# Attention scores from plain fp32 keys and zero-padded queries in place of fourfold split operands

## The edit

Keys are kept as one plain fp32 tile of 128 x 256 per attention: one product with the weights as they are, and one copy on ScalarE. Queries are one product too; VectorE multiplies it with a pattern of the scale and zeros into 4 blocks (2 in layer 2), so that in each block only one head of every 32 rows is not zero. A score product takes 32 rows of the keys and 32 rows of one block, in fp32. The steps that widened the weights are gone. The products that add the length mask take 32 rows of their operands where they took 128. Which engine makes the second copy of a group is now a letter per group (KEPT1, KEPT3). The last attention bias has a buffer of its own and is loaded with the others. The strings that place the steps (FILLS1, FILLS3), some orders of steps and the durations of the plan's model are new, so the number of filler products between steps is new too.

```diff
 def background(s):
 
     first = s == 0
-    return ["find_rows", "turn C CT"] + ["widen l0c"] * first + ["project k l0c", "project v l0c", "load_mask"] \
-        + ["widen l1c" if first else "widen l1s"] + ["project k l1c", "project v l1c"] \
-        + ["l2_ln_base", "apply l2_ln_base", "turn CM CMT"] + ["widen l2a"] * first \
-        + ["project k l2a", "project v l2a"] + ["widen l3c" if first else "widen l3s"] \
+    return ["find_rows", "turn C CT", "project k l0c", "project v l0c", "load_mask", "project k l1c", "project v l1c"] \
+        + ["l2_ln_base", "apply l2_ln_base", "turn CM CMT", "project k l2a", "project v l2a"] \
         + ["masks3", "mod", "mod_out"] * first
...
+KEPT1 = "ADAADDADDDAADDAAAADADDDDDDADDADAAADD"
+KEPT3 = "DADDDDDD"
...
-        wide = {(a, x): sb(f"wide_{x}_{a.name}", [P, 4 * P]) for a in attentions if a not in SAME_PLACE
-                for x in ("q" if a is L2A else "kq")}
-        wide[L2A, "k"] = wide[L1C, "k"]
-        wide |= {(a, x): wide[b, x] for a, b in SAME_PLACE.items() for x in "kq"}
-        whole = [sb(f"whole{s}", [P, 4, P]) for s in range(TILES)]
...
-        x_keys = sb("x_keys", [P, 4, S])
-        stacked_k = {a: sb(f"stacked_k_{a.name}", [P, 4, S]) for a in (L0C, L1C, L2A)} \
-            | {a: x_keys for a in (L0S, L1S, L3S)}
-        stacked_q_buffers = [[sb(f"stacked_q{s}{i}", [P, 4, P]) for i in range(2)] for s in range(TILES)]
+        q_scales = {(a.blocks, a.scale): sb(f"q_scales{i}", [P, a.blocks]) for i, a in enumerate((L0S, L1S, L2A))}
+        qk_biases = sb("qk_biases", [P, len(BIASED)])
+        x_keys = sb("x_keys", [P, S])
+        keys = {a: sb(f"keys_{a.name}", [P, S]) for a in context_attentions} | {a: x_keys for a in (L0S, L1S, L3S)}
+        query_buffers = [[sb(f"queries{s}{i}", [P, 4, P]) for i in range(2)] for s in range(TILES)]
-        stacked_q = {(a, s): stacked_q_buffers[s][i] for a, i in turns.items() for s in range(TILES)}
+        queries = {(a, s): query_buffers[s][i] for a, i in turns.items() for s in range(TILES)}
...
-            for i, s in ((1, 0), (1, 1), (0, 0)):
+            for i, s in ((1, 0), (1, 1), (0, 0), (0, 1)):
                 load(f"bias{i}{s}", pair_bias[i, s][:, :, :], t[f"bias{i}"][:, s])
-
-            sp.wait_ge(signals[1]["max_ready"], 2 * PLAN1.base[PLAN1.jobs.index((L1C, 0)) + 1])
...
-                if a.lengths is not None:
-                    for u, v, i, j in a.group(m):
-                        h = 32 * j + i
-                        pe.matmul(scores[:, bank + u, v * S:v * S + seen], ident16[:, h:h + 1].to_broadcast([P, P]),
-                                  length_mask[a.lengths][:, 0:seen], start=(v == 0), stop=False,
-                                  skip_group_check=True)
-                    if masked:
-                        for u in range(2):
-                            pe.matmul(scores[:, bank + u, :].rearrange("p (v k) -> p v k", v=2)[:, :, seen - P:seen],
-                                      ident16[:, :], diagonal[:, :].unsqueeze(1).to_broadcast([P, 2, P]),
-                                      start=False, stop=False, skip_group_check=True)
+                if a is L0S:
+                    for u in range(2):
+                        pe.matmul(scores[:, bank + u, :].rearrange("p (v k) -> p v k", v=2)[:, :, seen - P:seen],
+                                  ident16[:, :], diagonal[:, :].unsqueeze(1).to_broadcast([P, 2, P]),
+                                  start=True, stop=False, skip_group_check=True)
                 elif masked:
                     for u in range(2):
                         pe.matmul(scores[:, bank + u, :].rearrange("p (v k) -> p v k", v=2), ident16[:, :],
                                   target[:, s, :].unsqueeze(1).to_broadcast([P, 2, S]),
                                   start=True, stop=False, skip_group_check=True)
-                for v in range(2):
-                    for u, vv, i, j in a.group(m):
-                        if vv != v:
-                            continue
-                        at = a.tall * i
-                        last = pe.matmul(scores[:, bank + u, v * S:v * S + seen],
-                                         stacked_q[a, s][at:at + a.tall, j, :].bitcast(F32R),
-                                         stacked_k[a][at:at + a.tall, j, 0:seen].bitcast(F32R),
-                                         start=not (masked or a.lengths is not None), stop=True,
-                                         skip_group_check=True)
+                by_tile = sorted(a.group(m), key=lambda place: place[1])
+                if a.lengths is not None:
+                    for u, v, i, j in by_tile:
+                        rows_of = slice(ROW_TILE * i, ROW_TILE * (i + 1))
+                        h = ROW_TILE * i + j
+                        pe.matmul(scores[:, bank + u, v * S:v * S + seen],
+                                  ident16[rows_of, h:h + 1].to_broadcast([ROW_TILE, P]),
+                                  length_mask[a.lengths][rows_of, 0:seen], start=(v == 0 and not masked), stop=False,
+                                  skip_group_check=True)
+                for u, v, i, j in by_tile:
+                    rows_of = slice(ROW_TILE * i, ROW_TILE * (i + 1))
+                    last = pe.matmul(scores[:, bank + u, v * S:v * S + seen], queries[a, s][rows_of, j, :],
+                                     keys[a][rows_of, 0:seen], start=(v == 0 and not masked and a.lengths is None),
+                                     stop=True, skip_group_check=True)
                 last.then_inc(sig["scores_ready"], 1)
...
-                elif w == "project" and st.operand:
-                    x = st.args[0]
-                    src = source(a) if x == "k" else feat["XT"]
-                    src = own_xt[:, :] if a is L3S and x == "q" else tile(src, s)
-                    for j in range(4):
-                        last = product(j * P, P, wide[a, x][:, j * P:(j + 1) * P], src)
+                elif st.of_k:
+                    last = product(0, P, weight(a.layer, f"k{a.n}"), tile(source(a), s))
+                elif st.of_q:
+                    last = product(0, P, weight(a.layer, f"q{a.n}"), own_xt[:, :] if a is L3S else tile(feat["XT"], s))
                 elif w == "project":
                     last = product(0, P, tile(source(a), s), weight(a.layer, f"v{a.n}"))
                 elif w == "lengths":
 
-                    for j in range(4):
-                        last = product(0, S, q_row0[:, j, :].bitcast(F32R), stacked_k[a][:, j, :].bitcast(F32R),
...
-                if st.upper:
-
-                    act.wait_ge(sig[f"product_ready{st.lane}"], st.product)
-                    act.activation(upper[st.lane][:, :, :].rearrange("p j k -> p (j k)").bitcast(F32R), src[:, :], ACT.Copy)\
-                        .then_inc(sig[f"upper_ready{st.lane}"], 1)
-                    return
-                if w not in ON_ACT:
+                if not st.on_act:
                     return
                 act.wait_ge(sig[f"product_ready{st.lane}"], st.product)
-                if w == "spread":
+                if st.of_k and a.biased_qkv:
+                    need("cols")
+                    last = act.activation(tile(keys[a], s), src[:, 0:P], ACT.Identity, bias=qk_bias(a, "k"))
+                elif st.of_k:
+                    last = act.activation(tile(keys[a], s), src[:, 0:P], ACT.Copy)
...
-                    if plan.jobs[n][0].bias is not None:
+                    if not plan.kept_by_dve[plan.base[n] + m]:
...
-            def operand(a, st):
-
-                s, lane, x = st.tile, st.lane, st.args[0]
-                need("pieces")
-                if st.upper:
-                    dve.wait_ge(sig[f"upper_ready{st.lane}"], st.upper)
-                    src = step_bank(st).rearrange("p (j k) -> p j k", j=4)
+            def place_queries(a, st):
+
+                out = queries[a, 0 if a is L3S else st.tile][:, 0:a.blocks, :]
+                product = step_bank(st)[:, 0:P].unsqueeze(1).to_broadcast([P, a.blocks, P])
+                scales = q_scales[a.blocks, a.scale][:, :].unsqueeze(2).to_broadcast([P, a.blocks, P])
+                if a.biased_qkv:
+                    need("cols")
+                    last = dve.scalar_tensor_tensor(out, product, qk_bias(a, "q"), scales, op0=ALU.add, op1=ALU.mult)
                 else:
-                    bias = bias_wide[:, BIASED.index(f"{a.layer}_b{x}{a.n}"), :].unsqueeze(2).to_broadcast([P, 4, P])
-                    src = whole[lane][:, :, :]
-                    read_early(dve.tensor_tensor(src, step_bank(st).rearrange("p (j k) -> p j k", j=4), bias, ALU.add), st)
-                    link(dve.tensor_copy(upper[lane][:, :, :].bitcast(F32R), src))
-                if x == "k":
-                    out = stacked_k[a][:, :, s * P:(s + 1) * P]
-                else:
-                    out = stacked_q[a, 0 if a is L3S else s][:, :, :]
```

(119 more changed lines are left out.)

43 lines of the change are left out of this document (16 added, 27 removed), and 6 rows, old and new, of the table FILLS1.

## The computation

```python
def mha(q_in, k_in, v_in, wq, bq, wk, bk, wv, bv, mask, bias, H):   # the form of all seven
    q, k, v = heads(q_in @ wq + bq), heads(k_in @ wk + bk), heads(v_in @ wv + bv)
    attn = einsum("bhqd,bhkd->bhqk", q, k) * scale      # biases, masks differ by layer
    attn = softmax(where(mask, -inf, attn + bias))
    return einsum("bhqk,bhkd->bhqd", attn, v)
# layer 0 (no biases): lengths = sum(energy[:, :, 0, :] != 0); keys at or past the length are masked
x = layer0(x, ctx)        # l0s self, causal; l0c cross; layer norms; one hidden layer
x = layer1(x, ctx)        # l1s self and l1c cross, each with an added bias of 16 x 256 x 256
x = layer2(x, ctx)        # l2a cross; then s = silu(s @ A.T) + u_t over the 256 tokens
x = layer3(x, ctx)        # l3s self, l3c cross, gelu layer
```

## Baseline

| | us |
|---|---|
| median of 3 runs | 287.71 (286.92 to 288.34) |
| the profiled execution | 287.16 |
| span of its slowest core (core 3) | 285.3, granted clock 0.952 |
| spans of the eight cores | 277.6 to 285.3 |
| PE busy | 238.9 (84%), of it 57.9 in products on the filler into `turned` |
| DVE busy | 177.3 (62%) |
| ACT busy | 152.6 (53%) |
| chain that ended last, by engine | PE 41%, DVE 29%, ACT 18%, issue 7% |

### Profiler output for the unedited kernel

The page is one execution under the profiler, slowest core; times in us unless marked ns, Lnnn a source line. Parts: engine busy times, 40 slices in busy tenths (PEclk is TensorE's granted clock), DMA queues, the critical chain, the costliest instruction groups (busy, mean ns, idle before and its releaser), DMA issues.

```text
span 285.3 us, 5733 instructions; the slowest of 8 cores (277.6 to 285.3 us)
## 1 busy us (share of the span) xinstructions
PE 238.9 (84%) x2020; PEld 157.4 (55%) x2020; DVE 177.3 (62%) x616; ACT 152.6 (53%) x527; POOL 20.8 (7%) x60
## 2 busy tenths in 40 slices
PE   5988869898879878788898888977879996997993
PEld 2556548555646645646565454653649755653542
DVE  1365968878889688786666827667350276646632
ACT  2226646315667458458788861364427838526731
POOL 7000010011101101100000204110110000010011
PEclk9999977999999999995999999999598998899999
DMA  6999995000000000700000000000000000000000
GB/s 124 174 326 282 347 334 204 2 0 0 3 0 3 2 0 0 291 7 2 1 2 1 2 0 1 2 1 2 1 0 2 0 2 0 3 0 1 2 0 17
DMA packets 3921, 15.32 MB, mean 54 GB/s; under 512 B 944, under 2 KB 2608, under 8 KB 2992
## 3 DMA queue, kind: packets, MB, share of 16 engines
q1 hardware_dynamic: 3888, 14.90, 17.4%
HBM read 14.83 MB, written 0.07 MB: 52 GB/s over the span
## 4 chain that ended last, share of the span: by engine, by line
PE 41%; DVE 29%; ACT 18%; issue 7%; DMA 2%; POOL 1%; SPq 0%; POOLq 0%; DVEq 0%; ACTq 0%
ACT probs L1124 12%; PE turned L860 8%; PE chain_ps L899 7%; PE scores L899 6%; PE mixed L880 5%; DVE probs L1226 4%; DVE minus_max_raw L1231 3%; PE turned L790 3%; PE scores L842 3%; ACT probs_t L1137 2%; DVE whole L1307 2%; ACT upper L1152 2%; DVE stacked_q L1314 2%; PE scores L1018 2%; PE turned L1020 2%
## 5 line engine op out<-in xcount | busy, mean ns | idle before, releaser
L1124 ACT ACTIVATE probs<-probs,minus_max 128x256 f32<-128x256 f32 x96 | 47.7, 497 | 22.1 <-DVE minus_max L1226 17.4
L790 PE MATMUL turned<-filler 128*128 128x512 bf16 x218 | 57.9, 392 | 1.3 <-POOL filler L756 1.3
L860 PE MATMUL turned<-ident,probs 128*128 128x128 f32 x336 | 51.1, 294 | 6.6 <-ACT probs L1124 6.6
L1124 ACT ACTIVATE probs<-scores,minus_max 128x256 f32<-128x256 f32 (+1 forms) x80 | 35.2, 461 | 31.8 <-DVE minus_max L1235 22.5
L860 PEld LDWEIGHTS turned<-ident,probs 128*128 128x128 f32 x336 | 38.7, 148 | 18.5 <-ACT probs L1124 12.9
L1137 ACT ACTIVATE probs_t<-turned 128x512 f32<-128x512 f32 (+1 forms) x60 | 33.2, 577 | 10.8 <-PE turned L860 10.6
L790 PEld LDWEIGHTS turned<-filler 128*128 128x128 bf16 x218 | 20.2, 101 | 21.2 <-issue 4.5
L1226 DVE CUSTOM_DVE_ANT_0 probs<-scores,bias 128x256 f32<-128x256 f32 x64 | 23.7, 419 | 9.3 <-PE scores L842 9.2
L1247 DVE COPY probs_t<-turned 128x512 f32<-128x512 f32 (+1 forms) x28 | 18.2, 650 | 15.6 <-PE turned L860 15.3
L779 POOL TENSOR_TENSOR variance<-moments,eps 128x1 f32<-128x1 f32 x21 | 4.1, 194 | 259.2 <-DVE moments L1262 259.2
L1231 DVE TENSOR_REDUCE minus_max_raw<-scores 128x2 f32<-128x512 f32 (+1 forms) x32 | 19.8, 618 | 3.6 <-PE scores L842 3.6
(11 more groups left out here) (259 smaller groups left out, 388.3 us busy)
## 6 DMA issues: line engine op xcount, KB each, us to landing
bias<-in_bias SPq DMA_DIRECT2D x4, 2048.0 KB, 25.6
w_l<-in_w_l SPq DMA_DIRECT2D x2, 1024.0 KB, 15.2
rows<-in_rows SPq DMA_DIRECT2D x1, 1728.0 KB, 15.9
rows<-in_rows SPq DMA_DIRECT2D x1, 448.0 KB, 7.1
w_l<-in_w_l SPq DMA_DIRECT2D x1, 384.0 KB, 16.3
w_l<-in_w_l SPq DMA_DIRECT2D x1, 320.0 KB, 4.8
w_l<-in_w_l SPq DMA_DIRECT2D x1, 192.0 KB, 4.4
w<-in_w SPq DMA_DIRECT2D x1, 192.0 KB, 17.1
```

The costliest lines, as they stand in the source:

```text
L790: pe.matmul(out, filler[:, 0:P], filler[:, :], start=True, stop=True)
L860: last = pe.transpose(turned[:, half, q * S + c * P:q * S + (c + 1) * P], probs[gi % 2][:, 2 * half + q, c * P:(c + 1) * P], ident[:, :])
L1124: last = act.activation(probs[gi % 2][:, pos, 0:seen], src, ACT.Exp, bias=minus_max[:, gi % 2, pos:pos + 1], scale=-1.0 if a.added else 1. ...
```

## A guess before measuring

The prediction took a chain passing from engine to engine, not one full engine, to bound the kernel. A 27 us gain less 10 us price is 17 us, less 4 for other waits, giving about 275 us, range 265 to 288.

## Measured

New time over old: 0.9428, so faster.

| | us |
|---|---|
| median after (4 runs) | 272.44 (270.70 to 274.28) |
| median before, same chips (4 runs) | 288.02 (286.92 to 288.62) |
| ratio | 0.9428, 95% interval 0.9361 to 0.9496 |
| the profiled execution | 270.70 |
| span of its slowest core (core 7) | 268.9, granted clock 0.947 |

The kernel is 15.6 us (5.7%) faster. The page of after: busy time by engine, and the chain by engine and by line.

A forecast was written before the change was run, and what follows sets the result against it.

The forecast's parts named there:

- Some 18 of 26 key and query tiles on the chain, 1.5 us saved on each, 27 us: Making of key and query tiles: about 1.5 us saved on each of 26, some 18 on the path, 27 us.
- The first scores gain most, about 6 us: Before the first scores several operand steps stand in series, so about 6 of the 27 us are gained there.
- VectorE loses some 30 us, and the attentions are less held up: VectorE, busy 32.47 of 40 us from 60 to 100 us, loses some 30 us in all; attentions there wait less.
- The two row tiles (groups of 32 rows of the array) that the four products of a group use overlap: Score products on TensorE: a group's two row tiles overlap, so four fp32 products take about 0.9 us, not 1.8 in series.
- The rival, that they do not overlap: Score products: each group costs 1.3 us more, 57 us in all, half seen, about 292 us; slower was given 0.15.
- One reading under this step: Score products of before: four in rounded fp32 of 256 columns were taken to follow one another in 0.43 us.
- 20 us of TensorE more, half of it seen: 10 us: Score products in fp32: 0.45 us more for each of 44 groups, 20 us of TensorE, about half seen, 10 us.
- 4 us taken off for other waits: Whole kernel: 4 us taken off the 17 us gain for other waits that then end last.

## Afterwards

### Why the prediction was right

The kernel went from 288.0 to 272.4 us; the forecast was 275, with 265 to 288.

**The main cause.** The change shortened the steps that make keys and queries, and paid for it with longer score products. With the score products of the new kernel put into rounded fp32, and otherwise the same work in the same order, it took 258.5 us. So the shorter steps and the new schedule are worth 29.5 us, the fp32 score products cost 14.0, and 15.6 remain. With four products for one and one more pass over 128 x 512 elements in each of the 26 steps, the kernel took 294.9 us, 22.5 more: the length of these steps carries the gain.

**Some 18 of 26 key and query tiles on the chain, 1.5 us saved on each, 27 us.** A key tile without a bias went from about 2.5 us to 0.78, a query tile to 1.28: 1.7 and 1.3 us less. Tiles with a bias saved more (a query tile went from 3.03 to 1.18 us), so the average is nearer 1.7 than 1.5. The 33 us put back into these steps cost 22.5, a share of 0.68, which is what 18 of 26 (0.69) stands for. 29.5 us were measured for all but the price, of which about 4.5 us belong to something that the forecast had left out: which engine makes the second copy of each group. With those copies where they had been the kernel took 277.0 us. About 25 us are left for the operand steps and the rest: the new order, fewer fillers (44.7 us of them for 57.9), 3.7 us less in the products of the length mask, the last bias loaded earlier. No run parts these from the steps.

**The first scores gain most, about 6 us.** The first score product starts 4.6 to 7.6 us earlier, core by core, 5.6 on average.

**VectorE loses some 30 us, and the attentions are less held up.** It lost 28.2 (177.3 to 149.1). That its load held the kernel up has support: with 23 us of passes put on VectorE whose result nobody uses, the kernel took 293.4 us. A part of this is TensorE's clock, granted at 0.80 in part of layer 0, but at nearly the same mean clock (0.942 and 0.947) a core was still 13 us longer with the passes. It is not the one cause: with products and ScalarE copies added and nothing on VectorE the kernel took 286.5 us, 14 more. The chain hands over from engine to engine, and most of the time taken from any of the three in these steps is seen.

**The two row tiles (groups of 32 rows of the array) that the four products of a group use overlap, so about 0.9 us a group, not 1.8.** Measured 0.96 to 1.07, where 0.43 was before. The Trainium skill, page "TensorE: Matmul & The Clock Gate", section "Part 3: Packing small matmuls — row/col tiling", says that products in different row groups of the array run at the same time. The trace agrees: a plain fp32 product of 256 columns would take about 0.45 us by the projections' rate, and four took 0.96, not 1.8. The rival, that they do not overlap and the kernel takes 292 us, fell with it. One reading under this step was wrong: the four rounded products of before do not follow one another in 0.43 us. They overlap too, and about half of the 0.43 is start and end of the set (last part); the forecast did not rest on it, as it took the 0.43 as measured.

**20 us of TensorE more, half of it seen: 10 us.** This is the step that was mis-sized, though the outcome stayed in range. The score products hold TensorE for 19.4 us more, as forecast, but 14 us were seen (12.4 where each kernel is set against the kernel before that was timed beside it), 0.6 to 0.7 of them and not half; a further doubling of the products (302.6 us, 30 more) was seen to 0.7. The price was 14, not 10.

**4 us taken off for other waits.** Nothing in the runs answers to that term. It stood in for what the forecast did not know, and with the price 4 us too low and the copies' 4.5 us left out, the errors nearly cancel: 29.5 less 14 is 15.5, against 27 less 10 less 4, which is 13. That the forecast came within 3 us of the result is in part luck.

### What to carry to other kernels

In a kernel whose engines are each busy for 50 to 85% and hand over to one another, most of what a step costs is seen wherever it stands ahead of others: here 0.6 to 0.7 of what the score products gained or lost, about 0.6 of what the key and query steps got on TensorE and ScalarE (14 us of 25), nearly all of a VectorE pass in the query steps, and next to nothing of VectorE passes in one stage (in l1c 3.2 us more of them made it 0.2 us longer). So a preparation that makes a later product cheap is worth counting step by step against that product: a split into four pieces saved 14 us of score products and cost some 25. And when an engine loses work, look again at which engine makes the copies that either could make; that was worth 4.5 us.

The price itself may have room. Where two groups stood back to back, on four row tiles, their eight fp32 products held TensorE for 1.09 us, and a single group's four for 1.06. On core 2 seven pairs ran like this, and 30 of the 44 groups stood alone. Whether more pairs can be put together without holding up the other engines was not tried.

### What the runs showed of the hardware

- Products on different row tiles overlapped in plain fp32, in bf16 and in rounded fp32. Four products of 32 rows by 256 columns in fp32, two on each of two row tiles, took 0.96 to 1.07 us, where the rate of the projections of before (four of 128 columns in about 0.9, so 0.45 for 256) would give about 1.8 in series. The bf16 products of the length mask took 0.23 us for four on 32 rows, and 0.52 on 128 rows before (64.87 to 65.39). In rounded fp32 four took 0.43, but eight on four row tiles took 0.45 (225.48 to 225.93), and eight on two tiles of 64 rows 0.67 (189.53 to 190.20). In fp32 eight on four row tiles took 1.09 (216.66 to 217.75). The program need not alternate the tiles: in the kernel after, the two products of one row tile stand before the two of the other. Before (core 2), then after:

```profile
225.48 0.52 PE L842 MATMUL scores<-x_keys,stacked_q 32*128 32x256 f32 x8 [0.29 <-issue]
225.93 0.19 PE L984 MATMUL mixed<-ones,settled 64*1 64x1 f32 x2
...
189.53 0.74 PE L842 MATMUL scores<-stacked_k_l2a,stacked_q 64*128 64x256 f32 x8 [0.48 <-DVE stacked_q L1314]
190.20 1.25 PE L790 MATMUL turned<-filler 128*128 128x512 bf16 x5
...
216.66 1.16 PE L816 MATMUL scores<-x_keys,queries 32*128 32x256 f32 x16
217.75 0.19 PE L952 MATMUL mixed<-ones,settled 64*1 64x1 f32 x2
```

- A set of such products had a fixed part of about 0.2 us (an estimate). With the score products made twice, two sets directly behind each other took 1.93 us in l1c (below), 0.87 more than the 1.06 of one; four more rounded products on two tiles took 0.24 more (0.67 less 0.43). Both leave 0.19 us for start and end. So on two row tiles four fp32 products took 3.6 times the four rounded ones (0.87 to 0.24), but only 2.5 times with start and end. Core 5 of that run:

```profile
109.76 1.13 PE L798 MATMUL scores<-keys_l1c,queries 32*128 32x256 f32 x8
110.73 1.03 PE L820 MATMUL scores<-keys_l1c,queries 32*128 32x256 f32 x8
111.69 0.94 PE L856 MATMUL mixed<-probs_t,values_l1c 128*32 128x128 f32 x16
```

- With more work on VectorE TensorE's granted clock was lower: 0.886 to 0.942 over the eight cores, where the kernel after the change had 0.947 to 0.987. In the two parts of layer 0 it was 0.89 and 0.80 on core 4 (0.96 and 1.00 on core 2 of the kernel after), and TensorE's busy time was 9.6 us longer. The levels are 1.2 and 2.4 GHz. What the lower one costs is seen in the kernel after the change on core 7, whose granted clock was 0.50 (1.2 GHz) from 118 to 122 us: a group of scores held TensorE for 2.0 us there instead of 1.06. From the timeline:

```profile
119.15 2.08 PE L816 MATMUL scores<-keys_l1c,queries 32*128 32x256 f32 x8
...
121.15 1.08 PE L852 MATMUL mixed<-probs_t,values_l1c 128*32 128x128 f32 x16
```
